# A gate product copied by VectorE beside an exponential, and a routing spread over six tiles

### What is the reference?

```python
# x: (16, 128, 128) f32; D = 128, H = 176 hidden, E = 8 experts, top 2 of 8
x = x + tanh(g_xattn) * cross_attention(layernorm(x), ctx, mask)   # 16 heads of 8
xf = layernorm(x).reshape(2048, 128)
scores = softmax(xf @ gate_w.T)
_, idx = top_k(scores + gate_b, 2)
rw = zeros(2048, 8).at[rows, idx].add(scores at idx)
h = silu((xf @ w1[e] + b1[e]) * (xf @ w3[e] + b3[e]))              # every expert e
y = sum over e of rw[:, e] * (h @ w2[e] + b2[e])
z = silu((xf @ sw1 + sb1) * (xf @ sw3 + sb3)) @ sw2 + sb2          # shared expert
x = x + tanh(g_ffn) * (y + z)
```

### What was edited?

VectorE, and no longer ScalarE, copies z3 of tile 14, in whose turn ScalarE has the exponential. ScalarE's copy of tile 15 waits for that copy, which keeps the count of copies in order. The last five operations of routing group 2, so far all in tile 19's turn, are three there and two in tile 20's.

```diff
+EXP_TILE = 14
@@ ScalarE, copy_z3(n)
                 act_e.wait_ge(s_z3, n + 1)
                 need(act_e, s_z, n - Z_RING + 1)
+                if n == EXP_TILE + 1:
+                    act_e.wait_ge(s_z3_sb, n)
@@ ScalarE, behind_attention(n)
-                if n == 14:
+                if n == EXP_TILE:
                     route_exp(2)
@@ ScalarE, the loop over the tiles
-                if 2 <= n < ALL_TILES - 1:
+                if 2 <= n < ALL_TILES - 1 and n != EXP_TILE:
                     copy_z3(n)
@@ VectorE
+            def copy_z3_beside_exp(n):
+                dve.wait_ge(s_z3, n + 1)
+                need(dve, s_z, n - Z_RING + 1)
+                dve.tensor_scalar(z3[:, n % Z_RING], z3_bank[n % Z_RING], ecols_sb[:, 1, n % TILES:n % TILES + 1], None,
+                                  ALU.add).then_inc(s_z3_sb, 1)
@@ VectorE, behind_attention(n)
-                if 15 <= n <= 19:
-                    route(2, 4 * (n - 15) + 2, 4 * (n - 15) + (6 if n == 19 else 5))
+                if 15 <= n <= 18:
+                    route(2, 4 * (n - 15) + 2, 4 * (n - 15) + 5)
+                if 19 <= n <= 20:
+                    route(2, 3 * (n - 19) + 18, min(3 * (n - 19) + 20, 22))
@@ VectorE, the loop over the tiles
                     finish(c - 1)
+                if n == EXP_TILE:
+                    copy_z3_beside_exp(n)
                 if 2 <= n < ALL_TILES:
                     gate(n)
```

### Where does the old version spend its time?

One profiled execution on the slowest core, in us unless ns is written; L12 is line 12 of the kernel. 1 busy time (PEld: TensorE's weight loads), 2 busy tenths in 40 slices (PEclk: granted clock), 3 DMA queues, 4 the chain that ended last, 5 costly groups with the idle time before them and its releaser, 6 DMA issues.

```text
span 242.8 us, 5820 instructions
## 1 busy us (share of the span) xinstructions
PE 216.0 (89%) x2043; PEld 153.1 (63%) x2043; DVE 170.2 (70%) x382; ACT 166.8 (69%) x320; POOL 153.8 (63%) x207
## 2 busy tenths in 40 slices
PE   1596798897999989989999999898999999999994
PEld 0253255564676765656676888666778888888862
DVE  3665667878789678894599855599746676567663
ACT  2211247674677775669698779986878878988891
POOL 6767464758698675749449785564657556765640
PEclk9998879999999999999999999999999999999998
DMA  6537775868556555120824332042382544243301
GB/s 211 176 113 203 211 213 154 243 185 238 162 154 168 158 140 162 34 55 8 152 68 132 112 108 91 11 123 89 132 156 62 132 159 127 64 120 127 106 1 43
DMA packets 28709, 30.97 MB, mean 128 GB/s; under 512 B 4392, under 2 KB 21032, under 8 KB 28680
## 3 DMA queue, kind: packets, MB, share of 16 engines
q1 hardware_dynamic: 26896, 29.60, 43.5%
q10 hardware_dynamic: 760, 0.79, 1.1%
q0 software_dynamic: 1024, 0.21, 0.5%
HBM read 25.07 MB, written 4.26 MB: 121 GB/s over the span
## 4 chain that ended last, share of the span: by engine, by line
PE 53%; DVE 14%; DMA 10%; issue 10%; POOL 7%; ACT 2%; ACTq 2%; SPq 1%; DVEq 0%; POOLq 0%
POOL hid_lo L583 5%; DMA stack<-max_t 4%; DVE neg_max L870 4%; PE bank L1352 4%; PE bank L1358 4%; PE bank L1353 4%; PE bank L1185 3%; DMA parts_scratch<-qk_parts 3%; PE score_banks L1125 3%; PE score_banks L1149 3%; PE bank L1274 2%; PE score_banks L1272 2%; PE bank L1272 2%; PE bank L1273 2%; PE score_banks L1274 2%
## 5 line engine op out<-in xcount | busy, mean ns | idle before, releaser
L583 POOL TENSOR_TENSOR hid_lo<-xin,hid_hi 128x512 fp32r<-128x512 f32 x49 | 63.8, 1303 | 39.3 <-ACT hid_hi L782 38.2
L870 DVE TENSOR_REDUCE neg_max<-score_banks 128x8 f32<-128x1024 f32 x32 | 39.0, 1220 | 17.0 <-PE score_banks L1149 16.9
L639 ACT ACTIVATE probs<-prob_banks 128x1024 f32<-128x1024 f32 x32 | 32.4, 1014 | 13.0 <-PE prob_banks L1162 13.0
L526 POOL DMA_DIRECT2D stack<-max_t x32 | 19.6, 614 | 21.5 <-ACT max_t L632 20.9
L782 ACT ACTIVATE hid_hi<-xin 128x512 fp32r<-128x512 f32 x52 | 32.4, 624 | 0.3
L1352 PE MATMUL bank<-hid_hi,we_hi 128*128 128x512 f32 x52 | 21.5, 413 | 0.1
L976 DVE SCALAR_TENSOR_TENSOR stack<-score_banks,ecols_sb,stack 128x512 f32<-128x512 f32 (+1 forms) x18 | 13.5, 747 | 11.4 <-PE score_banks L1274 6.1
L976 DVE SCALAR_TENSOR_TENSOR stack<-prob_banks,ecols_sb,stack 128x512 f32<-128x512 f32 (+1 forms) x17 | 12.7, 748 | 12.0 <-PE prob_banks L1274 7.8
L1358 PE MATMUL bank<-hid_lo,we_hi 128*128 128x512 f32 x52 | 20.7, 399 | 0.0
L1353 PE MATMUL bank<-hid_hi,we_lo 128*128 128x512 f32 x52 | 20.5, 395 | 0.0
L976 DVE SCALAR_TENSOR_TENSOR stack<-bank,ecols_sb,stack 128x512 f32<-128x512 f32 (+1 forms) x17 | 12.7, 748 | 9.4 <-PE bank L1274 5.3
(11 more groups left out here) (166 smaller groups left out, 603.3 us busy)
## 6 DMA issues: line engine op xcount, KB each, us to landing
weight_rows<-routing_scratch SPq DMA_DIRECT2D x16, 256.0 KB, 3.3
parts_scratch<-qk_parts SPq DMA_DIRECT2D x7, 384.0 KB, 3.6
stack<-parts_scratch SPq DMA_DIRECT2D x14, 192.0 KB
we_in<-experts SPq DMA_DIRECT2D x7, 312.0 KB, 4.6
xin<-xc SPq DMA_DIRECT2D x8, 256.0 KB, 4.2
mask_in<-mk SPq DMA_DIRECT2D x8, 256.0 KB, 3.1
stack<-parts_scratch SPq DMA_DIRECT2D x14, 128.0 KB
weight_rows<-routing_scratch SPq DMA_DIRECT2D x8, 224.0 KB, 3.0
```

The source lines that it names most:

```text
L583: pool.tensor_tensor(hid_lo[:, n % HID_RING], hid_of(n), hid_hi[:, n % HID_RING], ALU.subtract).then_inc(s_hid_lo, 1)
L639: act_e.activation(probs[:, n % PROB_RING], prob_banks[:, :, :], ACT.Exp, scale=QSCALE)\
L870: dve.tensor_reduce(neg_max[:, b % 2, :, 0, G * h:G * h + G], score_banks[:, :, :].rearrange("p g (h k) -> p g h k", h=G), AX.X, ALU.max, ...
```

### How long did it take before?

| what | value |
|---|---|
| median of 3 runs | 243.8 us |
| the profiled execution | 244.59 us, span 242.8 us |
| PE busy | 216.0 us (89%) |
| DVE busy | 170.2 us (70%) |
| ACT busy | 166.8 us (69%) |
| POOL busy | 153.8 us (63%) |
| PE busy in the window 155 to 160 us | 3.66 of 5.00 us |
| PE busy in the window 165 to 170 us | 4.18 of 5.00 us |
| DVE busy in 160 to 165 and 165 to 170 us | 4.80 and 4.86 of 5.00 us |
| PE busy in 180 to 200 and 200 to 220 us | 20.00 and 20.00 of 20.00 us |
| PE's waits from 172 us to the end | one, 0.5 us, on the last chunk's scaled output |

### What did the forecast say?

Between 150 and 172 us ScalarE and VectorE in turn were taken to hold up TensorE. Gains of 0.7 + 1.0 us or a little more, about 1.7 us of 243.8, gave 242.1 us, with 8 in 10 for 241.3 to 243.5.

### Did it help?

The edit saved 0.67% of the run time.

The changed kernel has a median of 243.35 us in 21 runs (241.33 to 248.97), against 244.72 us for the kernel before in 21 runs beside them. The ratio is 0.9933, with a 95% interval of 0.9907 to 0.9960: 0.7% faster, or about 1.6 us. The ratio leaves out the runs of either kernel that were more than 1.5% above its fastest, so it is not the quotient of the two medians (0.9944).

The account below looks back on a forecast made before the run.

Parts of the forecast that it names:

- That time gained here reaches the end: From 172 us on TensorE has no gap but one of 0.5 us at the very end, so its gain should last.
- The first term, the copy: Around the last routing's exponential: without ScalarE's gate product copy before the SiLU table load, SiLU, weighing and TensorE move up about 0.7 us.
- The second term, the held operation: In the tile with five routing operations: moving the last two a tile later removes about 1.0 us of VectorE's chain.
- A wait of 0.1 to 0.2 us in tile 20: In the tile that also adds the finished chunk: VectorE gets 0.45 us more, and TensorE may wait 0.1 to 0.2 us.
- The way to the other side: With phases moved, two small operations or the chunk's addition wait about 1 us each inside GpSimd's subtraction: 244.5 us; no separate chance.
- The absolute time: Whole kernel: 242.1 us from 243.8 us, with 8 in 10 for 241.3 to 243.5 us.

### Why was the prediction right?

The main cause of the gain is that two of TensorE's waits for a free bank became shorter: the one behind ScalarE's exponential, from 0.90 to 0.32 us, and the one that came of a VectorE operation held by GpSimd's subtraction in tile 19, from 0.82 us to none. It is shown. Between the exponential of tile 14 and the copy of tile 23's gate product the kernel takes 21.58 us in place of 23.21 us, and the rest behind it takes 68.28 us with and without the change. The part between the two is called the stretch. In these 1.63 us are two separate terms, and each was run alone. With only the copy of tile 14's gate product moved to VectorE the stretch is 0.57 us shorter; with only the last two routing operations moved from tile 19 to tile 20 it is 0.97 us shorter, and 1.06 us shorter when that is added to the moved copy. These are single profiles; the whole runs show the full change clear of noise, and of the halves only the copy (ratio 0.9949, 0.9914 to 0.9985; for the spreading 0.9986, 0.9949 to 1.0023).

- **That time gained here reaches the end.** It was argued from TensorE's having no gap behind the stretch but one of 0.5 us at the very end. Right: the 68.28 us behind are equal to 0.01 us, and the ratio 0.9933 (0.9907 to 0.9960) is about 1.6 us.
- **The first term, the copy.** ScalarE loads the exponential's table, takes the exponential and loads the SiLU's table; the copy stood between the last two, and the SiLU is what VectorE's weighing and TensorE's bank wait for. The mechanism was right; 0.7 us was forecast, and 0.57 us measured with the copy moved alone. The term took the copy's whole duration of 0.67 us, but its record overlaps that of the exponential by 0.09 us (it starts at 152.77, and the exponential runs from 152.60 for 0.26 us), so only what comes between the end of the exponential and the table load (152.86 to 153.46) could go. That VectorE had room for the copy is right too: it stood idle 2.43 us there before it multiplied tile 14's gate product, and with the copy this multiplication comes earlier, 0.71 us behind the start of the exponential's table load in place of 2.21 us.
- **The second term, the held operation.** The last of the five routing operations in tile 19 took 1.25 us because it started inside GpSimd's 1.30 us subtraction, and TensorE then stood 0.82 us. Taking the operation out of GpSimd's way was forecast to give 1.0 us or a little more; it gave 0.97 us alone and 1.06 us with the copy moved too, and the operation takes 0.23 us in the changed kernel. The gain is larger than the 0.82 us of the row of TensorE's wait. Where it waits, 1.56 us pass from the start of the matmul ahead of the wait to the start of the second one behind it, and 0.47 us where it does not: a wait that vanishes gives back 1.09 us here. Two runs show that the start is the cause. The kernel before places four of these small routing operations in each of the tiles 15 to 18, and five in tile 19. With the fifth operation given to tile 15, so that the last one starts 0.12 us ahead of the subtraction, it takes 0.23 us and the stretch is 22.42 us, though VectorE does the same 21 operations in the same five tiles. With the fifth given to tile 18, another operation starts inside the subtraction and takes 1.21 us in place of 0.21 us, and nothing is gained (23.16 us). The Trainium skill, SBUF — State Buffer, section "Who interferes with whom", says that a VectorE instruction with two SBUF inputs contends with a GpSimd instruction that reads SBUF, and that whichever is issued first has the port for the whole instruction. The traces agree with it: the operations held (1.25, 1.24, 1.21 and 0.82 to 0.83 us) have two SBUF inputs and end 0.07 to 0.09 us behind the subtraction. The runs show which operations are held and until when; that it is the port was not tried apart.
- **A wait of 0.1 to 0.2 us in tile 20**, where the two operations meet the adding of the finished chunk, was forecast. It does not appear in the changed kernel. With the spreading alone, where VectorE runs 0.24 us later for a reason that stays open, TensorE loses about 0.09 us behind tile 19's weighing. The forecast sum of 1.7 us was 0.7 + 1.0 and took nothing off for this wait. It stands against 1.63 us = 0.57 + 1.06 in the trace: the first term was 0.13 us too large, and the second a little too small.
- **The way to the other side**, that after the shift other operations would start inside a subtraction and wait about 1 us each: no such wait came about. In tiles 16 to 19 GpSimd's subtraction starts 0.82 or 0.83 us behind the first routing operation after the weighing, before and after (ScalarE's split lies between weighing and subtraction), so the phases moved together. The fourth operation starts 0.74 to 0.77 us behind the first one, just ahead of the subtraction, and only a fifth falls inside. In tile 20 it was close, and the forecast had not worked it out: the cast starts 0.20 us before the end of a subtraction and takes 0.25 us in place of 0.18 to 0.20, and the operation that used to be held starts 0.08 us behind that end. That it clears the subtraction there is in part luck.
- **The absolute time.** 242.1 us was forecast from a base of 243.8 us, and 243.35 us was measured, near the upper end of the range of 241.3 to 243.5. The base of the larger set is 244.72 us; the ratio on the old base gives 243.8 x 0.9933 = 242.2 us. Whole runs of the changed kernel go from 241.33 to 248.97 us, so that the median lies in the range says less than the 1.63 us of the trace.

### What carries over to other kernels?

An operation with an unusually long row beside its neighbours of the same size is a lead: look at what the engine next to it does at that moment. Where VectorE works on two SBUF tensors beside GpSimd, the place of a small operation can count more than its number: in tiles 16 to 19 four fit ahead of the subtraction, and the fifth took 1.25 us in place of 0.23. And around a change of ScalarE's function, whatever can go to an idle engine should not stand between the two table loads; its worth is read from the end of the one record to the start of the next (0.60 us here, of which 0.57 came), not from the operation's duration (0.67). And a wait of TensorE that vanishes altogether can be worth more than its row: compare the starts of the matmuls on both sides (1.09 us against 0.82 here).

### What did the runs show of the hardware that was not expected?

One VectorE operation made long by GpSimd's subtraction is left in every run: the product of the exponential with the reciprocal in tile 15 takes 0.82 us (158.19 in the changed kernel), and ends behind GpSimd's subtraction (157.63 to 158.92). The two operations ahead of it start in the same subtraction and are not held:

```profile
157.71 0.21 DVE L936 TENSOR_REDUCE r_sum<-r_a 128x8 f32<-128x64 f32 x1
157.95 0.20 DVE L938 RECIPROCAL r_sum<-r_sum 128x8 f32<-128x8 f32 x1
158.19 0.82 DVE L940 TENSOR_TENSOR r_score<-r_a,r_sum 128x64 f32<-128x64 f32 x1
```

They read one SBUF tensor each. VectorE's large operations with one input in PSUM and one in SBUF are not held either: the weighing at 164.28 us takes 0.74 us with GpSimd's subtraction running since 163.54. What taking that last hold away would be worth was not tried. The other way round little is seen: where a VectorE operation with two SBUF inputs starts 0.06 to 0.12 us ahead of the subtraction, the subtraction's own row is 1.31 to 1.33 us, at most 0.03 us above the usual 1.30.

Whole runs of this kernel scatter by more than the change is worth: 12 runs of the spreading alone gave a ratio with an interval of 0.74%, more than the gain of 0.4% that its trace shows. The stretch between two events of the trace is the finer measure: two kernels whose held operation only changes place differ by 0.05 us in it, while the others differ from the kernel before by 0.57 us or more. No kernel was profiled twice, so its own scatter is known only by such comparisons. The part behind the stretch took 68.20 to 68.30 us in all six traces, while the part ahead of it took 149.76 to 153.54 us.
